# Interleaving the square and normalise passes of an RMS norm over four token tiles

### What is the reference?

```python
xn = _layernorm(x)
x = x + attn_ref(xn) + moe_ref(xn)

def attn_ref(x):
    xi = rmsnorm(x @ down_w + down_b, norm1_w)     # 1024 -> 512 features; this rmsnorm is changed
    o1 = _branch(xi[..., :256], window 10, shift 5)
    o2 = _branch(xi[..., 256:], window 20, shift 10)
    x = x + concatenate([o1, o2]) @ up_w + up_b
    return x + gelu(rmsnorm(x, norm2_w) @ ffn_w1 + ffn_b1) @ ffn_w2 + ffn_b2

def rmsnorm(x, w):
    return x * jax.lax.rsqrt(jnp.mean(x * x, axis=-1, keepdims=True) + 1e-6) * w
```

### Which lines change?

The loop over tiles is split in two functions. `xi_sq(nt)` holds the squares, the sums, Ln, Exp and the broadcast; `xi_norm(nt)` holds the four multiplications. `xi_sq` of tile `nt + 1` is recorded ahead of `xi_norm` of tile `nt`. The broadcast alternates between the banks `PC` and `PA`. The squares of a tile go to one of two halves of `SQ`, and in it to two slots, where they had four: chunks 2 and 3 are written over chunks 0 and 1 ahead of the four matmuls, so the sum takes chunks 2 and 3 twice. `SQ` stays one `Res`, and `PS` and `RSTD` stay single.

```diff
--- before.py
+++ after.py
@@ -567,36 +567,51 @@
                 for c in range(4):
                     P.op("vector", (lambda c=c: v_.memset(XI3[:, c, 2048:2052], 0.0)),
                          wr=[rXI])
-                for nt in range(NNT):
+                BCB = [(PC, rPC), (PA, rPA)]
+
+                def xi_sq(nt):
+                    sl = 1024 * (nt % 2)
                     for c in range(4):
-                        sq = SQ[:, 512 * c: 512 * c + 512]
+                        sq = SQ[:, sl + 512 * (c % 2): sl + 512 * (c % 2) + 512]
                         P.op("vector", (lambda c=c, nt=nt, sq=sq: v_.tensor_tensor(
                             sq, XI3[:, c, 512 * nt: 512 * nt + 512],
                             XI3[:, c, 512 * nt: 512 * nt + 512], ALU.mult)),
                             rd=[rXI], wr=[rSQ])
                     for c in range(4):
-                        sq = SQ[:, 512 * c: 512 * c + 512]
+                        sq = SQ[:, sl + 512 * (c % 2): sl + 512 * (c % 2) + 512]
                         P.op("tensor", (lambda c=c, sq=sq: t_.matmul(
                             PS[0:1, 0:512], CS["onesb"][:, 0:1], sq,
                             start=(c == 0), stop=(c == 3))),
                             rd=[rSQ, rCS["onesb"]], wr=[rPS])
-                    P.op("scalar", (lambda: s_.activation(
+                    P.op("scalar", (lambda nt=nt: s_.activation(
                         RSTD[0:1, :], PS[0:1, 0:512], AF.Ln,
                         bias=CS["epsc"][0:1, 1:2], scale=1.0 / 512)),
                         rd=[rPS, rCS["epsc"]], wr=[rRSTD])
                     P.op("scalar", (lambda: s_.activation(
                         RSTD[0:1, :], RSTD[0:1, :], AF.Exp, scale=-0.5)),
                         rd=[rRSTD], wr=[rRSTD])
-                    P.op("tensor", (lambda: t_.matmul(
-                        PC[:, 0:512], CS["onesf"][0:1, 0:128], RSTD[0:1, 0:512],
+                    pcb, rpcb = BCB[nt % 2]
+                    P.op("tensor", (lambda pcb=pcb: t_.matmul(
+                        pcb[:, 0:512], CS["onesf"][0:1, 0:128], RSTD[0:1, 0:512],
                         start=True, stop=True)),
-                        rd=[rRSTD, rCS["onesf"]], wr=[rPC])
+                        rd=[rRSTD, rCS["onesf"]], wr=[rpcb])
+
+                def xi_norm(nt):
+                    pcb, rpcb = BCB[nt % 2]
                     for c in range(4):
-                        P.op("vector", (lambda c=c, nt=nt: v_.scalar_tensor_tensor(
-                            XI3[:, c, 512 * nt: 512 * nt + 512], PC[:, 0:512],
-                            CS["n1c"][:, c: c + 1],
-                            XI3[:, c, 512 * nt: 512 * nt + 512], ALU.mult, ALU.mult)),
-                            rd=[rPC, rCS["n1c"], rXI], wr=[rXI])
+                        P.op("vector", (lambda c=c, nt=nt, pcb=pcb:
+                             v_.scalar_tensor_tensor(
+                                 XI3[:, c, 512 * nt: 512 * nt + 512], pcb[:, 0:512],
+                                 CS["n1c"][:, c: c + 1],
+                                 XI3[:, c, 512 * nt: 512 * nt + 512],
+                                 ALU.mult, ALU.mult)),
+                            rd=[rpcb, rCS["n1c"], rXI], wr=[rXI])
+
+                xi_sq(0)
+                for nt in range(NNT):
+                    if nt + 1 < NNT:
+                        xi_sq(nt + 1)
+                    xi_norm(nt)
                 P.replay(blk)
 
             SCP = PF[:, 0:2048]
```

### What did one profiled run look like?

One profiled execution on the slowest core, in us unless ns is written; L12 is line 12 of the kernel. 1 busy time (PEld: TensorE's weight loads), 2 busy tenths in 40 slices (PEclk: granted clock), 3 DMA queues, 4 the chain that ended last, 5 costly groups with the idle time before them and its releaser, 6 DMA issues.

```text
span 2960.6 us, 30147 instructions; the slowest of 8 cores (2927.8 to 2960.6 us)
## 1 busy us (share of the span) xinstructions
PE 2567.5 (87%) x11144; PEld 1125.3 (38%) x11344; DVE 558.9 (19%) x699; ACT 627.2 (21%) x966; POOL 61.6 (2%) x80
## 2 busy tenths in 40 slices
PE   3865565666896978999999999999999999999999
PEld 1321332332342433444444444444444444444443
DVE  6113752643114000010010011011001001000010
ACT  2332233330110211112212211211211221122222
POOL 0000000000000010000000000000000000000000
PEclk9985555556896989999999999999999999899999
DMA  6020000007000047007007007007007007003011
GB/s 153 8 45 1 1 1 1 1 1 114 1 1 1 1 62 109 1 1 114 1 1 114 0 1 114 1 1 114 1 1 114 1 1 114 0 1 57 31 41 43
DMA packets 65621, 100.92 MB, mean 34 GB/s; under 512 B 4819, under 2 KB 40148, under 8 KB 65484
## 3 DMA queue, kind: packets, MB, share of 16 engines
q0 software_dynamic: 58080, 80.78, 18.5%
q1 hardware_dynamic: 7404, 18.20, 1.9%
HBM read 171.36 MB, written 8.39 MB: 61 GB/s over the span
## 4 chain that ended last, share of the span: by engine, by line
PE 84%; issue 7%; DVE 4%; DMA 2%; ACT 2%; SPq 0%; another core or an unknown queue 0%; DVEq 0%; POOL 0%; ACTq 0%; POOLq 0%
PE PF L1104 31%; PE PF L1085 29%; PE PF L993 4%; PE PF L968 4%; PE PBF L667 3%; PE PF L682 3%; PE PF L381 2%; DMA WE<-e2w 1%; PE PBF L910 1%; PE PF L624 1%; PE PF L556 1%; DVE H L957 1%; PE PBF L341 1%; DMA c_qb<-qb 1%; PE PF L697 1%
## 5 line engine op out<-in xcount | busy, mean ns | idle before, releaser
L1104 PE MATMUL PF<-WE,EHS 128*128 128x512 bf16 x4016 | 922.8, 383 | 34.5 <-DMA WE<-e2w 10.2
L1085 PE MATMUL PF<-XN,WE 128*128 128x512 bf16 x4012 | 903.7, 385 | 18.9 <-DMA WE<-e1w 14.3
L1092 ACT ACTIVATE EHS<-PF,c_eb1c 128x512 bf16<-128x512 f32 x512 | 351.9, 687 | 1372.2 <-PE PF L1085 1370.1
L1104 PEld LDWEIGHTS PF<-WE,EHS 128*128 128x128 bf16 x4096 | 392.1, 98 | 552.8 <-issue 131.4
L1085 PEld LDWEIGHTS PF<-XN,WE 128*128 128x128 bf16 x4096 | 404.6, 99 | 512.9 <-issue 74.3
L1122 DVE SCALAR_TENSOR_TENSOR S<-PF,WTM,S 128x1024 bf16<-128x1024 f32 x128 | 164.3, 1283 | 1714.7 <-PE PF L1104 1490.0
L667 PE MATMUL PBF<-c_idb,E 120*120 120x120 bf16 (+1 forms) x288 | 91.2, 317 | 52.7 <-DVE E L661 15.1
L968 PE MATMUL PF<-H,WF 128*128 128x512 bf16 x502 | 120.0, 401 | 7.9 <-ACT MID L975 6.8
L993 PE MATMUL PF<-WF,MID 128*128 128x512 bf16 x500 | 115.4, 379 | 4.6 <-ACT MID L975 3.9
L682 PE MATMUL PF<-PTS,VT 120*32 120x120 bf16 x272 | 70.9, 261 | 36.6 <-ACT UPIN L707 1.1
L667 PEld LDWEIGHTS PBF<-c_idb,E 120*120 120x120 bf16 (+1 forms) x288 | 48.7, 169 | 93.0 <-issue 90.7
(11 more groups left out here) (129 smaller groups left out, 969.1 us busy)
## 6 DMA issues: line engine op xcount, KB each, us to landing
WE<-e1w POOLq DMA_DIRECT2D x32, 1024.0 KB, 40.6
WE<-e2w POOLq DMA_DIRECT2D x32, 1024.0 KB, 20.3
XST<-x SPq DMA_DIRECT2D x16, 512.0 KB, 3.5
out<-OST SPq DMA_DIRECT2D x16, 512.0 KB, 2.6
WF<-f1w POOLq DMA_DIRECT2D x1, 4096.0 KB, 28.6
WF<-f2w POOLq DMA_DIRECT2D x1, 4096.0 KB, 52.6
WR<-r1w POOLq DMA_DIRECT2D x1, 2048.0 KB, 29.5
WDOWN<-dw POOLq DMA_DIRECT2D x1, 1024.0 KB, 17.3
```

Of the source, the lines that this page charges most:

```text
L1085: (lambda m=m, nt=nt, k=k, ps=ps, slot=slot: t_.matmul(ps[:, 0:512], WE13[slot][:, k, 128 * m: 128 * m + 128], XN3[:, k, 512 * nt: 512 * n ...
L1092: P.op("scalar", (lambda e=e, m=m, ps=ps: s_.activation(EHS3[:, m, 0:512], ps[:, 0:512], AF.Silu, bias=CS["eb1c"][:, 16 * e + m: 16 * e + ...
L1104: lambda k=k, h2=h2, tcl=tcl, e=e, PEx=PEx: t_.matmul(PEx[0:128, 512 * h2: 512 * h2 + 512], EHS3[:, k, 128 * tcl: 128 * tcl + 128], WE23[: ...
```

### How long did it take before?

| what | value |
|---|---|
| time, median of 2 runs | 2953.87 us (2937.91 to 2969.83) |
| the profiled execution: time, span of its slowest core | 2962.16 us, 2960.6 us |
| spans of the 8 cores | 2927.8 to 2960.6 us |
| granted TensorE clock, mean of cores 0 to 3 / 4 to 7 (medians) | 0.897 / 0.889 |
| TensorE matmul busy | 2567.5 us (87%) |
| VectorE / ScalarE busy | 558.9 us (19%) / 627.2 us (21%) |
| expert stage (from about 830 us) on TensorE | 2041.4 us busy of 2130 us |

### What was predicted before the run?

It took the stretch between down projection and Q/K/V projection to be bound by a serial chain, not engine throughput: 48.9 - 31.5 = 17.4 us saved, 2953.9 - 17.4 = 2936.5 us, predicted as 2937 us, range 2914 to 2960 us.

### Faster or slower?

Faster: a run takes 0.71% less time than it did.

The changed kernel takes 2918.2 us (median of 33 runs) and the kernel before takes 2937.5 us (median of 32 runs timed beside them on the same chip). The ratio is 0.9929, with a 95% interval of 0.9911 to 0.9947: about 20.9 us (2937.5 x 0.0071), between 15.6 and 26.1 us. Faster by 0.7%, well inside the 2% band, and clear of noise. The two medians themselves differ by 19.3 us (a ratio of 0.9934): some executions of every kernel here take longer, up to 15%, while the cores of one die show a lower clock, and the ratios in this document are formed without those more than 1.5% above the fastest.

The account below looks back on a forecast made before the run.

Parts of the forecast that it names:

- 48.9 us becomes 31.5 us: Between down projection and Q/K/V projection: 2.16 us first squares, four loops of 6.47 us, about 3.5 us last normalisation.
- The loop of sum, Ln, Exp and broadcast sets the new pace, 6.47 us: Same stage: one statistics bank, one factor buffer and TensorE's queue keep this loop serial, 6.47 us against 12.22 us a tile.
- It comes off the end whole: Nothing else runs in that stretch, so the whole 17.4 us saved there should leave the kernel's time.
- The clock is already low there, so the matmuls keep their lengths: Same stage: granted clock already 0.52, TensorE busy 19.25 of 51 us, so matmul lengths stay unchanged.
- The way to end slower: Long expert stage: clock lower by 0.02 from a shifted start adds some 42 us, about 2978 us; no separate chance given.

### Why the prediction held, and what it left out

The prediction was 2937 us with a range of 2914 to 2960, and a gain of 17.4 us, from 48.9 us to 31.5 us in the stage of the first norm. The kernel took 2918.2 us against 2937.5 us beside it. The ratio of 0.9929 makes the gain 20.9 us, between 15.6 and 26.1; the medians differ by 19.3 us.

- **The main cause of the gain is the order: VectorE squares the next tile and normalises the last one while TensorE and ScalarE make the next factors.** With the new order, but one broadcast bank and four slots for the squares as before, and the broadcast recorded behind the normalisation, the kernel took 0.9937 (0.9920 to 0.9955) of the time before. With the new buffers and the old order it was at 1.0001 (0.9988 to 1.0014). VectorE's idle time in the stage fell from 27.2 to 9.2 us while its work stayed the same.
- **"48.9 us becomes 31.5 us" held.** From the first square to the Q/K/V projection the median of the 8 cores is 48.9 us before and 31.5 us after.
- **"The loop of sum, Ln, Exp and broadcast sets the new pace, 6.47 us" held, at 6.40 us.** The next sum starts 0.07 us before the broadcast ends. Issuing the four sum matmuls twice added 2.93 us to every tile (9.33 us), although VectorE had idle time to hide in. A fifth square, 0.53 us more of VectorE in each tile, left the pace at 6.39 us. The loop is closed by TensorE's queue, in which the next sum stands behind the broadcast: Ln had read the single bank of sums 2.83 us before the next sum started (238.83 and 241.66 us), so the single bank was not what it waited for. No run tried the next sum ahead of the broadcast.
- **"It comes off the end whole" held within the interval.** Doubling the sums put 11.7 us into the stage and 11.3 us onto the time, in a single run. The stage gave 17.4 us in the median core, and the two measures of the gain are 19.3 and 20.9 us, the latter with an interval that reaches down to 15.6. What lies between is not explained. Other stages differ by as much: from the first to the last matmul of the FFN the cores took 352.4 to 359.2 us (median 355.4) before and 349.6 to 357.0 us (median 353.2) in the changed kernel, with no change to that code.
- **"The clock is already low there, so the matmuls keep their lengths" held.** In both kernels the sum matmuls of the second to fourth tile last 0.58 or 0.59 us. Only the first tile's sum is shorter on some cores, in either kernel. On core 0 of the changed kernel its first two matmuls lasted 0.38 us, and it took 2.30 us from its start to Ln instead of 2.88; on core 1 of the kernel before it took 2.29 us. Ahead of it TensorE had ended a dense projection, busy 23.07 of 24 us at a granted clock of 1.00, and had stood still for 3.98 us. In the last 27 us, from the end of the first sum on, the granted clock was 0.50 with TensorE busy for 15.45 us. The Trainium skill, in "TensorE: Matmul & The Clock Gate" under "Part 1: The HAM clock gate", says that the default is the halved clock and that activity releases it; the trace agrees with it here, with 1.00 in the dense projection and 0.50 in the stage.
- **The level was off by more than the change.** The prediction took the median of two runs, 2953.9 us, as the time of the kernel before. Beside the changed kernel it was 2937.5 us, near the lower of those two runs (2937.9). So the predicted time is 19 us above the measured one, although the predicted gain, 17.4 us, is within 3.5 us of the 20.9 measured. The predicted 2937 us is the time of the kernel before almost to the microsecond: the range would have held with no gain at all, so the time alone does not bear out the mechanism; the stage and the runs above do. In the profiled execution of before (2962.2 us) the experts show where such a difference in level lies: from their first matmul to the end they took 1870.5 us on the slowest core and 1843.4 us on a core whose whole span was 2933.6 us. The sum should have started from such cores (2928 to 2935 us), not from the median of two runs.
- **The way to end slower, a lower clock in the experts from a shifted start, at 2978 us, did not occur.** On core 0 the experts took 1843.7 us behind the changed stage and 1843.4 us before, and the window that holds them had a granted clock of 0.98 in both. That rival's time lay outside the predicted range of 2914 to 2960 us, though it was called the strongest.
- **What the prediction passed over** is the second broadcast bank. It is not needed for speed, but it is needed for the place where the broadcast is recorded. With one bank and the broadcast of tile n+1 recorded ahead of the normalisation of tile n, that normalisation waits for the wrong broadcast (and uses its factors), the old pace of 12.2 us returns, and the kernel took 0.9991 (0.9976 to 1.0006) of the time before. Having only two slots for the squares of a tile, which lets the sum take chunks 2 and 3 twice and leaves chunks 0 and 1 out of it, bought nothing: with four slots, and so the sum of all four chunks, the gain was the same within the intervals.

The change leaves ScalarE's order as it was, Ln and Exp tile after tile, and it costs no table loads: none appears between Ln and Exp in either kernel, and the next one, 1.28 us, stands behind the stage at the first activation of the projection. The Trainium skill, in "ScalarE: Activation LUTs" under "Table sets: the hidden batching unit", says that one set holds both ln and exp, so that one load serves both. The trace agrees, with four pairs of Ln and Exp in the stage and no load among them.

### What carries over to other kernels?

When a stage passes one tile through several engines in turn, its time per tile is the sum of the steps. Putting the next tile's independent step in front of this tile's last one brings it to the longest loop that shares a single buffer or queue, and that loop can be summed from the timeline of the serial kernel before anything is changed. Where waits are derived from the order of recording, as here, put each write of a shared buffer behind the reads of its old content, or give it a second buffer; a write recorded too early turns into a wait and, as here, hands the reader the wrong content. The gain is then gone although no engine's queue has changed: 0.9991 of the time before, against 0.9937. Take the base of a forecast from undisturbed cores, not from a median of two runs.

### What did the hardware show that was not expected?

- One more wait costs time even where what it waits for is long over. In the kernel with one bank and the broadcast recorded late, the broadcast waits for Exp and also for the normalisation of the tile before. That normalisation ended at 235.07 us (231.74 + 3.33), 0.94 us ahead of the broadcast's start at 236.01. Yet TensorE is idle for 1.75 us ahead of it where the changed kernel has 1.64 us: 0.11 us more in each tile but the first, and a pace of 6.51 us for 6.40. That the extra wait is the cause is argued from the rows, not isolated.
- The clock can fall in the middle of a group of four matmuls. On core 0 of the changed kernel the first two sum matmuls lasted 0.38 us and those of the next tile 0.58 or 0.59 us, after TensorE had been idle for 3.98 us; in the one-bank kernel with the late broadcast, after the same 3.98 us, the first one already lasted 0.58 us. That alone makes the stretch of core 0 of the changed kernel 30.9 us where the other cores have about 31.5.
